# A hand-ordered attention and mixture-of-experts kernel: an order of steps per engine, 32 by 32 tiles for local scores, four global heads at once, shorter routing

**Profile.** One profiled execution on the slowest core, in us unless ns is written; L12 is line 12 of the kernel. 1 busy time (PEld: TensorE's weight loads), 2 busy tenths in 40 slices (PEclk: granted clock), 3 DMA queues, 4 the chain that ended last, 5 costly groups with the idle time before them and its releaser, 6 DMA issues.

```text
span 100.3 us, 1848 instructions; the slowest of 8 cores (97.6 to 100.3 us)
## 1 busy us (share of the span) xinstructions
PE 76.2 (76%) x649; PEld 46.6 (46%) x649; DVE 69.4 (69%) x169; ACT 44.2 (44%) x94; POOL 33.7 (34%) x48
## 2 busy tenths in 40 slices
PE   0000638499499989599999999999649999999940
PEld 0000304198397666376766644654433343346730
DVE  4549281998789889999799999996993000219741
ACT  1310403439096786433474730073341697975000
POOL 7969217907122024241103910279930000000000
PEclk9999999999999999999999999999975999999995
DMA  2989995027610058200049994000000000000011
GB/s 51 233 208 263 229 264 211 18 94 220 167 46 7 13 103 139 95 0 0 13 127 158 211 246 105 0 10 0 0 0 0 0 7 0 0 0 7 0 52 52
DMA packets 7065, 8.39 MB, mean 84 GB/s; under 512 B 1312, under 2 KB 5088, under 8 KB 7056
## 3 DMA queue, kind: packets, MB, share of 16 engines
q1 hardware_dynamic: 6624, 7.77, 31.6%
q10 hardware_dynamic: 432, 0.50, 2.5%
HBM read 7.04 MB, written 1.54 MB: 86 GB/s over the span
## 4 chain that ended last, share of the span: by engine, by line
PE 50%; DVE 22%; DMA 10%; issue 5%; DVEq 5%; POOL 1%; SPq 1%; ACT 1%; POOLq 1%
PE bank L496 26%; DMA xin<-in_x 10%; PE bank L735 9%; PE bank L493 3%; PE bank L489 3%; PE bank L490 3%; DVE xin L884 3%; DVE kpad L1063 2%; DVE qpad L1057 2%; PE bank L547 2%; DVE hid L881 2%; DVE sT L887 2%; PE bank L529 2%; DVE mxp L1067 1%; DVE sc L884 1%
## 5 line engine op out<-in xcount | busy, mean ns | idle before, releaser
L514 PE MATMUL bank<-k,xin 128*128 128x128 f32 (+1 forms) x9 | 3.2, 444 | 11.9 <-DVE xin L884 11.9
L858 ACT ACTIVATE prob<-bank 128x512 f32<-128x512 f32 (+1 forms) x20 | 10.1, 559 | 2.3 <-PE bank L496 2.2
L735 PE MATMUL bank<-hid,down_w 128*128 128x512 f32 x18 | 11.0, 696 | 0.0
L489 PE MATMUL bank<-xh,up_hi 128*128 128x512 f32 x18 | 9.0, 498 | 1.6 <-DVE hid L881 1.6
L1197 POOL TENSOR_TENSOR hid<-hid,wrow 128x512 f32<-128x512 f32 x8 | 9.9, 1268 | 0.3 <-DMA wrow<-cw_rows 0.3
L1185 POOL TENSOR_TENSOR maxd<-mxp,k 128x256 f16<-128x256 f32 x6 | 3.7, 616 | 18.6 <-DVE mxp L1067 18.6
L1179 POOL TENSOR_TENSOR up_lo<-up_w,up_hi 128x256 fp32r<-128x256 f32 x9 | 6.6, 733 | 9.4 <-ACT up_hi L796 9.4
L881 DVE TENSOR_TENSOR z<-xT,bank 128x512 f32<-128x512 f32 x1 | 0.7, 687 | 10.9 <-PE bank L735 10.9
L490 PE MATMUL bank<-xh,up_lo 128*128 128x512 f32 x18 | 8.0, 446 | 0.0
L493 PE MATMUL bank<-xl,up_hi 128*128 128x512 f32 x18 | 8.0, 446 | 0.0
L866 ACT ACTIVATE hid<-bank 128x512 f32<-128x512 f32 x9 | 5.3, 594 | 6.0 <-PE bank L493 5.9
(11 more groups left out here) (179 smaller groups left out, 187.0 us busy)
## 6 DMA issues: line engine op xcount, KB each, us to landing
wrow<-cw_rows SPq DMA_DIRECT2D x8, 256.0 KB, 6.8
up_w<-in_w_up SPq DMA_DIRECT2D x3, 384.0 KB, 9.1
down_w<-in_w_down SPq DMA_DIRECT2D x1, 576.0 KB, 9.7
xin<-in_x SPq DMA_DIRECT2D x1, 320.0 KB, 10.4
k<-in_c ACTq DMA_DIRECT2D x1, 304.0 KB, 7.6
k_strips<-k_planes SPq DMA_DIRECT2D x2, 144.0 KB, 3.6
k_strips<-k_planes SPq DMA_DIRECT2D x1, 288.0 KB, 4.5
xin<-in_x SPq DMA_DIRECT2D x1, 256.0 KB, 3.5
```

The source lines that it names most:

```text
L489: pe.matmul(ps, w_hi, x_hi, start=True, stop=False)
L735: ins = pe.matmul(banks[Y][:], down_w[:, TILES[n], :], hid[:, n, :], start=n == 0, stop=n == NUP - 1)
L858: freed(s, act.activation(prob[:, t % NPROB, 0:cols], ps[:, 0:cols], ACT.Exp, scale=Q_SCALE))
```

**Starting point.**

- median of 3 runs: 101.97 us (101.46 to 102.3)
- profiled execution: span 100.3 us on core 0, cores 97.6 to 100.3
- busy PE, DVE, ACT, POOL: 76.2, 69.4, 44.2, 33.7 us
- chain that ended last: PE 50%, DVE 22%, DMA 10%
- mean granted clock of the cores: 0.916 to 0.989

**Computes.**

```python
xn = layernorm(x)
qkv = xn @ w_qkv + b_qkv                       # 16 heads of 8
# heads 0 to 3: causal attention over all earlier tokens
# heads 4 to 15: causal, and at most 32 tokens back (local)
s = attention(q, k, v) @ w_out + b_out
scores = sigmoid(xn @ gate_w.T); sfc = scores + gate_bias      # 16 experts in 4 groups
# a group's score is the sum of its two best sfc; the 2 best groups stay
# of their experts the 4 best are taken, weights = scores / their sum * 2.5
y = sum over experts of w_e * ((silu(xn @ Wg_e.T) * (xn @ Wu_e.T)) @ Wd_e.T)
y = y + (silu(xn @ Ws_g.T) * (xn @ Ws_u.T)) @ Ws_d.T           # shared
g = silu(xn + y)
out = x + s * g
```

**Change tried.** The kernel is rewritten around the same arithmetic; the host's part is the same.

- **Order.** In place of the one string each engine has a list of its own, with PSUM banks written after the @ in PE's list. NPROB goes from 8 to 25.
- **Start.** x.0 and x.1 are asked for ahead of the up weights; of x, a partition takes four tokens that follow one another (`x_quads`), and the copies after the transpose put the columns in order. The transposes are in four tiles, the copies too. PE starts with six matmuls on zeros. The root is ACT's Sqrt and DVE's reciprocal; tables are loaded by hand (sqrt, silu, exp). POOL waits until four tiles are normalised (`quiet`). The identity matrix is the first load on ACT's queue, then small, gate columns, k16 and the rest of k32. ACT does `vones` (the former L782) ahead of the splits of weights and x.
- **Gate and values** are three fp32r matmuls each with the weights wqkv and gate side by side (`vg`, 144 columns); xT is gone, and the residual goes into the down bank by two identity matmuls (`res`).
- **Local scores.** No pads and no mask buffers: masks are 512 columns in all against -1e30 times the identity (`far_eye`), and each block is four matmuls, one for a head, with 32 rows and 32 columns of weights straight from the strips. `lm` and `ls` have 36 such matmuls each where there were nine.
- **Global.** `gm` and `gs` do four heads in a step, each in a bank of its own: all masks first, then the heads one after another, product by product. Queries are shifted in three steps (`qf.late`, `qf.early`, `qf.x`), and the joined maxima are made apart for early and late.
- **Routing** has five parts and some 30 operations: pair sums and a maximum give a group's score, match_replace picks the four.
- **wglobal** comes by four DMAs in place of four ACT copies; qx is made on POOL.

Letters of PE's list: ug, uu are the gate and up halves of a chunk, dn the down product, rp the repeated values, vo, vh values of other and halo tokens, ct the turn of the routing weights, gp the global products, fo, pl, pr fold and projection. The core of the diff:

```diff
-NPROB = 8
+NPROB = 25
...
+PE_ORDER = """
+zero.6 xT.0@0 xT.1@1 qk@23 ug.0@4 vg.0@5 xT.3@6 vg.1@7 ug.1@0 k.2@1 vh@2 vb@6 ug.2@3 uu.0@5 rp.0@6 xT.2@7 uu.1@1 ug.3@4
+rp.1@0 ug.4@5 rp.4@2 ug.5@3 vo@6 k.1@4 ug.6@7 ug.7@5 lm.0.1@0 lm.1.0@2 lm.0.0@3 ug.8@7 gm.1.0123@5460 lm.1.1@2 lm.2.0@3
+rp.2@7 res@4 lm.2.1@5 dn.0 ls.0.1@0 gm.x.0123@2137 rp.3@5 ls.0.0@6 ls.2.1@0 ls.1.1@7 gm.f1.0123@5163 ls.1.0@0 ct@7
+uu.2@3 ls.2.0@1 uu.3@2 gm.f0.0123@7603 pv.2@1 pv.1@5 pv.0@2 gm.0.0123@7301 uu.4@6 uu.5@5 qf.late@7 dn.1 gs.2.0123@0173
+dn.2 qf.early@6 uu.6@2 gs.1.0123@3516 dn.3 qf.x@0 dn.4 gs.3.0123@7623 dn.5 uu.7@5 gs.4.0123@0162 dn.6 gp.2@7
+gs.0.0123@5263 gp.3 gp.4 uu.8@0 gp.1@1 gp.0 dn.7 fo.0@2 fo.1@3 dn.8 pl.0@5 pr.0 pl.1@6 pr.1
+"""
+
+ACT_ORDER = """
+load.ident load.small load.gate load.k16 load.k32 repeat table.sqrt sq.0 vones wh xh.1 xh.0 uh.0 uh.1 sq.1 table.silu
+uh.2 qh uh.3 kh.0 xh.3 vx.0 vx.1 kh.2 uh.4 si.0 uh.5 far si.1 uh.6 uh.7 vh xh.2 ident si.2 si.3 si.4 uh.8 si.5 si.6 kh.1
+si.7 vo si.8 table.exp le.0.1 le.0.0 le.2.1 le.1.1 cT le.1.0 le.2.0 no.2 no.1 qc.late no.0 ge.2.3 ge.2.1 qc.early ge.2.0
+ge.2.2 ge.1.3 ge.1.0 ge.1.1 qc.x ge.1.2 ge.3.1 ge.3.2 ge.3.0 ge.4.3 ge.4.2 ge.3.3 ge.4.0 ge.4.1 ge.0.1 ge.0.3 ge.0.0
+ge.0.2 su.1 su.0 tz
+"""
+
+DVE_ORDER = """
+zeros st.0 ln.0 st.1 xl.0 xl.1 ln.1 hb ql xl.3 kl.0 vl.0 bs vl.1 kl.2 rt.0 rt.1 tm.0 vhl vm.0 xl.2 vm.1 rt.2 rt.3 vm.4
+kl.1 lm.0.1 lm.1.0 lm.0.0 gm.1.1 gm.1.0 gm.1.3 lm.1.1 tm.1 lm.2.0 vm.2 lm.2.1 gm.1.2 gm.x.3 vm.3 gm.x.1 gm.x.2 rt.4
+gm.f1.3 gm.f1.1 gm.x.0 gm.f1.2 tm.2 gm.f1.0 tm.3 gm.f0.0 gm.f0.3 gm.f0.2 gm.f0.1 gt.late gm.0.0 gm.0.2 gm.0.3 gm.0.1
+tm.4 gt.early tm.5 lc.1 tm.6 tm.7 lc.0 tm.8 gc.0 gc.1 z ou.0 ou.1
+"""
+
+POOL_ORDER = """
+fill.rows fill.wglobal fill.ones fill.gtop quiet.4 wlo ulo.0 ulo.1 ulo.2 ulo.3 ulo.4 ulo.5 ulo.6 ulo.7 qx ulo.8 md.1.0
+md.0.1 md.1.1 md.0.0 md.2.1 md.2.0 wg.1 wg.2 wg.3 wg.4 wg.5 wg.6 wg.7 wg.8
+"""
+
+SP_ORDER = """
+x.0 wqkv x.1 up.2 up.0 planes up.1 down wout wglobal xres q k.0 k.2 qs.0 ks.0 qs.1 ks.1 qs.2 ks.2 k.1 os cw wrows.0
+wrows.1 wrows.2 wrows.3 out.0 out.1
+"""
...
+                if s.kind == "x":
+                    c = s.args[0]
+                    ins = sp.dma_start(xin[:, 4 * c:4 * (c + 1), :], x_quads[c])
+                    ins.then_inc(x_loaded[c], 16)
+                    if c == 1:
+                        sp.dma_start(xin[:, 2 * 4, :], x[OWN + OTHER:TOKENS]).then_inc(x_loaded[1], 16)
...
+                if s.kind == "zero":
+
+                    pe.wait_ge(zeros_ready, 1)
+                    for _ in range(s.args[0]):
+                        over(banks[BANKS - 1][:], zeros[:, 0:P], zeros[:], start=True, stop=True)
...
+                elif s.kind == "qk":
+
+                    x_high(0)
+                    pe.wait_ge(w_hi_ready, 1)
+                    q, k = fill(("q",)), fill(("k", 0))
+                    pe.matmul(q[:], w_hi[:, 0:D], xh[:, 0:OWN], start=True, stop=False)
+                    pe.matmul(k[:], w_hi[:, D:2 * D], xh[:, 0:OWN], start=True, stop=False)
+                    pe.wait_ge(w_lo_ready, 1)
+                    pe.matmul(q[:], w_lo[:, 0:D], xh[:, 0:OWN], start=False, stop=False)
+                    x_split(0)
+                    done(("q",), pe.matmul(q[:], w_hi[:, 0:D], xl[:, 0:OWN], start=False, stop=True))
+                    pe.matmul(k[:], w_lo[:, D:2 * D], xh[:, 0:OWN], start=False, stop=False)
+                    done(("k", 0), pe.matmul(k[:], w_hi[:, D:2 * D], xl[:, 0:OWN], start=False, stop=True))
+                elif s.kind == "k":
...
+                    pe.wait_ge(w_lo_ready, 1)
+                    f = (slice(2 * D, NW), slice(2 * D, 2 * D + BLK), slice(2 * D + BLK, 3 * D))[c]
+                    n = f.stop - f.start
+                    tiles = range(2 * s.args[0], 2 * s.args[0] + 2) if c == 0 else range(CHUNKS[c][0] // P, (CHUNKS[c][0] + CHUNKS[c][1]) // P)
+                    ps = fill(s.key)
+                    for i, t in enumerate(tiles):
+                        cols = slice(P * t, P * (t + 1))
+                        pe.matmul(ps[:, n * i:n * (i + 1)], xh[:, cols], w_hi[:, f], start=True, stop=False)
+                        pe.matmul(ps[:, n * i:n * (i + 1)], xh[:, cols], w_lo[:, f], start=False, stop=False)
+                        ins = pe.matmul(ps[:, n * i:n * (i + 1)], xl[:, cols], w_hi[:, f], start=False, stop=True)
+                    done(s.key, ins)
+                elif s.kind == "vb":
                     pe.wait_ge(wout_loaded, 16)
                     pe.wait_ge(small_loaded, 16)
...
+                elif s.kind == "res":
+
+                    x_split(0)
+                    pe.wait_ge(ident_r_ready, 1)
+                    ps = fill(("y",)) if s.banks else banks[at.bank(("y",))]
+                    pe.matmul(ps[:], ident_r[:], xh[:, 0:OWN], start=s.key == FIRST_Y, stop=False, skip_group_check=True)
+                    pe.matmul(ps[:], ident_r[:], xl[:, 0:OWN], start=False, stop=False, skip_group_check=True)
...
+                elif s.kind == "lm":
+
+                    g, p = s.args
+                    G = g + 1
+                    pe.wait_ge(far_eye_ready, 1)
+                    pe.wait_ge(k16_loaded, 16)
+                    pe.wait_ge(q_loaded[strips_of(G)], 16)
+                    pe.wait_ge(k_loaded[strips_of(G)], 16)
+                    ps = fill(s.key)
+                    if p == 0:
+                        over(ps[:, 0:2 * BLK], far_eye[:], const16("first_max")[:, 0:2 * BLK], start=True)
+                        over(ps[:, 2 * BLK:BANK], far_eye[:], win.unsqueeze(1).broadcast_to([P, PBLK - 1, 2 * BLK]))
                     else:
+                        over(ps[:], far_eye[:], win.unsqueeze(1).broadcast_to([P, PBLK, 2 * BLK]), start=True)
+                    spans = [(0, 0, OWN + HALO * p, BLK), (0, BLK, PIECE * p, BLK)]
+                    spans += [(i, 2 * BLK * i, PIECE * p + BLK * (i - 1), 2 * BLK) for i in range(1, PBLK)]
+                    for i, col, k0, cols in spans:
+                        q0 = PIECE * p + BLK * i
+                        for h in range(GHEADS):
+                            ins = over(ps[head(h), col:col + cols], q_strips[head(h), G, q0:q0 + BLK], k_strips[head(h), G, k0:k0 + cols],
+                                       stop=i == PBLK - 1)
...
+                elif s.kind == "ls":
+
+                    g, p = s.args
                     G = g + 1
+                    ps = fill(s.key)
+                    over(ps[:, 0:BLK], far_eye[:], const16("first_score")[:, BLK * p:BLK * (p + 1)], start=True)
+                    over(ps[:, BLK:BANK - BLK], far_eye[:], win.unsqueeze(1).broadcast_to([P, PBLK - 1, 2 * BLK]))
+                    over(ps[:, BANK - BLK:BANK], far_eye[:], win[:, 0:BLK])
+                    pe.wait_ge(maxd_ready, nth(POOL_STEPS, ("md", g, p)))
+                    tops = maxd[:, g, PBLK * p:PBLK * (p + 1), :].unsqueeze(2).broadcast_to([P, PBLK, 2, BLK])
+                    over(ps[:].rearrange("p (j a q) -> p j a q", a=2, q=BLK), const16("neghead"), tops)
                     for b, col, q, cols in local_spans(p):
...
+                elif s.kind == "gm":
+
+                    what = s.args[0]
+                    pe.wait_ge(far_eye_ready, 1)
+                    pe.wait_ge(k16_loaded, 16)
+                    pe.wait_ge(q_loaded[1], 16)
+                    if what == "x":
                         pe.wait_ge(qx_ready, 1)
+                    else:
+                        pe.wait_ge(k_loaded[1], 16)
+                    if what in ("x", "f0", "f1"):
                         pe.wait_ge(o_loaded, 16)
+                    tiles = [(t, fill(t), head(t[2])) for t in tiles_of(s)]
+                    if what in (0, 1):
+                        for t, ps, r in tiles:
+                            over(ps[:].rearrange("p (b a k) -> p b a k", a=2, k=P)[:, :, 0, :], far_eye[:],
+                                 const16("late_key").unsqueeze(1).broadcast_to([P, 2, P]), start=True)
+                        q0 = PIECE * what
+                        for t, ps, r in tiles:
+                            over(ps[:, 0:P], q_strips[r, 0, q0:q0 + P], k_strips[r, 0, q0:q0 + P])
+                        for t, ps, r in tiles:
+                            done(t, over(ps[:, P:3 * P], q_strips[r, 0, q0 + P:q0 + PIECE], k_strips[r, 0, q0:q0 + PIECE], stop=True))
+                    elif what == "x":
+                        for t, ps, r in tiles:
...
+                elif s.kind == "gs":
+                    j = s.args[0]
+                    emptied_by(pe, ("qf", ("x", "early", "late", "late", "late")[j]))
+                    tiles = [(t, fill(t), head(t[2])) for t in tiles_of(s)]
+                    spans, col = [], 0
+                    for k, q, cols in GTILES[j]:
+                        spans.append((k, q, col, cols))
+                        col += cols
+                    first = True
+                    for k, q, col, cols in spans:
                         if diagonal(k, q):
```

(71 more changed lines are left out.)

1291 lines of the change are left out of this document (547 added, 744 removed).

**Predicted.** PE was taken as the bound, with DVE nearly full too in the middle stretch before the change. 34.0 + 26.9 + 23.7 + 2.15 = 86.7, plus 1.7 around the span, gave 88.4 us, range 82 to 97.

**Effect.** The edit saved 16.8% of the run time.

The rewritten kernel takes 85.28 us (median of 4 runs, 84.15 to 85.78) for 101.72 us before on the same chip: a ratio of 0.8325, 95% interval 0.8227 to 0.8423, so 17% faster. The forecast was 88.4 us with a range of 82 to 97. A second measurement of the same kernel on another chip gave 84.8 us and 0.819 (0.8138 to 0.8242). The profiled execution took 85.24 us; its slowest core, 6, spans 83.0 us, and 2.2 us lie around it (1.7 in the forecast).

The account below looks back on a forecast made before the run.

Parts of the forecast that it names:

- stage D: From the first shifted query to the last product on DVE: 23.7 us forecast for 24.2 before.
- Stage A: From the start to the first projection: no change, 12.4 us forecast for 12.2 before.
- What PE wins ahead of this is lost behind that wait: Before the first projection: PE transposes sooner, but ACT's vones waits for constants until 9.3 us; 12.3 us results.
- Stage B: From the first projection to the first local maximum: 34.0 us reached for 39.5, so -5.5.
- I add 2.0 (a rise near 25 us; ...): Ahead of the first local maximum: PE still starts at 1.2 GHz, +2.0 us; bounds 0 and 5.0.
- the wait of xT.3: After the first projections: PE, there at 17.6 us, waits for the second normalisation behind ACT, until about 18.3 with the transpose.
- Stage C: From the first local maximum to the first shifted query: 26.9 us forecast for 34.5, so -7.6.
- 18 ns each: Local maxima and scores: 432 small tiles at the fold's rate, twelve steps 14.2 us for 7.0, +7.2; ends +2.4 and +14.1.
- rival 1: Local tiles run freely side by side (7 ns) or PE's clock rises at once: 82 to 84.5 us; chance 0.13.
- PE is the bound alone: First local maximum to first shifted query: DVE's list takes at most 21 us, under PE's 26.9.
- Rival 3: Local tiles of four row groups writing one bank can't overlap: 47 us more, 135 us in all, slower; chance 0.08.
- Global steps: Global maxima and scores, four heads at once: 0.33 us a group, masked 0.75; savings of 2.3 to 2.8 us per listed set.

Follow-up runs that it names:

- experiment 1: The rewritten kernel with ACT's step vones moved from ahead of the splits to behind the sixth silu: 86.59 us, ratio 0.851 to the kernel before.
- experiment 3: The rewritten kernel without PE's six matmuls on zeros at the start: 85.08 us, ratio 0.821 to the kernel before.
- experiment 4: The rewritten kernel with the loop over heads outside the one over blocks in local maxima and scores: 88.29 us, ratio 0.8557 to the kernel before.
- experiment 5: The rewritten kernel with global steps doing heads one after another, each head's masks then its two products: 87.84 us, ratio 0.8549 to the kernel before.
- early_routing: The rewritten kernel with routing's last DVE step, the turn of the weights on PE and its copy made sooner: 88.36 us, ratio 0.8667 to the kernel before.
- experiment 8: The rewritten kernel with other PE work put ahead of the weighed down products, weight rows as late as ever: 84.1 us, ratio 0.823 to the kernel before.
- experiment 11: The rewritten kernel with vones late, second root and routing early, rows held, downs later, uu.7 in another bank, vm.4 ahead of routing: 83.56 us, no ratio.

**Why the prediction was right or wrong.**

- **Direction and size.** Faster by 17% where 13% was forecast; inside the range, 3.1 us from the value. But the sum came out near by luck, because its misses cancel: stages B and C were 6.6 us too long in it, stage D 2.9 us too short.
- **Stage A, right, with its mechanism.** "What PE wins ahead of this is lost behind that wait": with vones elsewhere the first projection comes at 10.36 us.
- **Stage B, the term "I add 2.0 (a rise near 25 us; ...)" failed**, and with it the figures that took the slow rate for granted: vg.0 at 0.21 a weight load (0.11 measured behind the rise), vg.1, ug.1 and k.2 at 2.9 us (1.7 measured), and the wait of xT.3. The prediction had noted that the old rise at 34 us stood in a stretch without gaps behind one that was broken up, and yet put the new one near 25 us for a list that leaves no gap from 12.4 us on. That the gaps were what made the old rise late fits experiment 1 (core 7 pauses 1.99 us at 15.7 and rises near 26.5, core 0 doesn't pause there and rises at 17.2), but no run isolates it: core 5 of the same execution pauses 1.13 us and runs at the upper rate right behind it, and the one late core of experiment 3 had no such gap. The rest of the stage, 10.8 us at the fast rate, measured 10.8.
- **The wait of xT.3** was right as a mechanism and too long: where PE comes at 15.7 it stops for 2.2 us (experiment 1), at 16.8 for 0.77 (core 0 of the kernel after), at 17.1 not at all; the forecast had PE there at 17.6 and still waiting.
- **Stage C, the term "18 ns each" was mis-sized**: 7 ns, the low end of its bounds, so rival 1's mechanism. 0.74 and 0.91 us a step for 1.07 and 1.29 make 4.3 us over twelve; of these 0.9 went to the strips, and 0.8 to three short stops (0.37, 0.22 and 0.22 us) for which the profile names nothing waited for. The fold wrote one bank, as the tiles do, and so was taken as the nearest row; the nearer one was the set of three row tiles at 6 ns. By experiment 4 it is the parts of the array that neighbours use that decide, not the bank they write. "PE is the bound alone" held.
- **Rival 3** is refuted: it needed 49 ns. The Trainium skill (TensorEngine Tiling (Array Packing), "Gotcha 1: PSUM Pressure") says that different row tiles can't access one bank at the same time. Here four that write different partitions of one bank start 7 ns apart, and putting them one after another costs 0.40 us a step: no serialisation shows, so where they write different partitions the measurement differs from the sentence. The floor of about 25 ns between starts, which the Trainium skill states (TensorE: Matmul & The Clock Gate, "Wait — 56ns, not 53.3ns?"), isn't seen either: 7 ns between different tiles.
- **Global steps**: 0.33 and 0.75 were forecast, 0.33 and 0.82 measured; by experiment 5 the masked groups lose all that the old order costs, and the unmasked ones nothing.
- **Stage D, the step "weighing rows ... both are covered" failed.** I had the first weighing at 57 and dn.1 after 60.9. The rows came sooner than that (55.1), but PE came sooner still, at 54.7, by what B and C had won. In the forecast the first weighing ended 3.0 us ahead of dn.1 (58.2 for 61.2), in the trace 1.8 us behind it (56.5 for 54.7): against PE the rows are nearly 5 us later, and the text's own test, "if the rows came 4 us later, 2 us would show", applies. To the 1.81 us comes the slow stretch behind it, some 1.6 us (41% of 3.9 us), which no rival priced: "Gone: PE's fall to 1.2 GHz" was wrong on this core, as one fall went and another came. Of the 3.4 us together some 0.5 were given back elsewhere in the stage. On the six cores without a fall only the pause is left of it.

**What to carry to other kernels.**

Price a wait of the bound engine with what its clock does afterwards: here pauses of 1 to 3 us were followed on some cores by a stretch at half speed and on others not (in the kernel after, on two of the six cores that paused longer than 1 us at dn.1; in early_routing, on six of seven that stopped), and 3.9 us at 0.59 after the pause of 1.81 nearly doubled its cost. And a pause that is removed may come back as short stops in the steps behind it, as in experiment 8. Check a cover against when the *other* side arrives in the forecast, not in the old trace: when everything ahead gets faster, a transfer that starts late by the old order is late. And moving a step sooner moves its DMAs too: ask what else uses the DMA engines then, the instruction packets included.

**What the runs showed that I had not expected.**

- Instructions arrive as packets of 16 KB on a DMA queue of their own, 8 in the span. In the dense stretch of tiles (about 30 matmuls a microsecond) they came 3.5 to 5 us apart; in early_routing, with 2 MB of weight rows at a DMA share near 1.0, the next one came 8 us after the last on core 1, and PE stopped on seven of eight cores, 1.3 to 3.0 us on each.
- Cores that run the same program with the same pauses get different clocks: in experiment 11 pauses of 1.04 and 1.54 us left two cores at full clock, pauses of 1.05, 1.40 and 1.43 us put three others to half. What decides between them no run here shows.
- A 32 by 32 tile with 64 columns costs 7 ns in a set of four and about 20 ns when its neighbours use the same rows and columns of the array (36 in 0.82 us with their tail).
